# Last stage of a two-layer graph network: additions by TensorE in PSUM over eight banks

**Trace summary.** One profiled execution on the slowest core, in us unless ns is written; L12 is line 12 of the kernel. 1 busy time (PEld: TensorE's weight loads), 2 busy tenths in 40 slices (PEclk: granted clock), 3 DMA queues, 4 the chain that ended last, 5 costly groups with the idle time before them and its releaser, 6 DMA issues.

```text
span 1835.3 us, 57953 instructions
## 1 busy us (share of the span) xinstructions
PE 982.5 (54%) x16034; PEld 861.0 (47%) x16034; DVE 1393.5 (76%) x3746; ACT 907.0 (49%) x2770; POOL 1196.0 (65%) x1193
## 2 busy tenths in 40 slices
PE   0546777877777789376751455544444499300000
PEld 0335666766666778265541444444444488300000
DVE  2458999989889899899951454545554599699999
ACT  0277666666666433277772333333333323566663
POOL 0777777777777078555547777777777557744442
PEclk9978888888888999656675666666666699755555
DMA  2135555555455434266643444444444443233332
GB/s 59 37 66 116 123 129 122 126 119 124 117 119 121 107 94 103 85 198 204 201 167 73 103 101 110 100 109 101 109 101 108 100 111 103 79 103 112 105 112 81
DMA packets 278228, 204.61 MB, mean 111 GB/s; under 512 B 94470, under 2 KB 246461, under 8 KB 278142
## 3 DMA queue, kind: packets, MB, share of 16 engines
q1 hardware_dynamic: 238078, 167.44, 32.2%
q0 software_dynamic: 25088, 25.74, 8.3%
q10 hardware_dynamic: 14976, 10.39, 2.2%
HBM read 125.32 MB, written 77.73 MB: 111 GB/s over the span
## 4 chain that ended last, share of the span: by engine, by line
POOL 34%; DVE 22%; issue 21%; ACT 5%; PE 5%; DMA 4%; DVEq 3%; SPq 3%; POOLq 2%; ACTq 0%
POOL work L552 20%; POOL work L511 7%; POOL acc L302 6%; DVE work L1105 4%; DVE work L1090 3%; DMA work<-in_x 2%; DVE work L962 2%; PE bank L1161 2%; DVE work L1095 2%; DVEq L297 1%; DVE onehot L906 1%; DVE acc L1026 1%; ACT acc L640 1%; POOL work L540 1%; DVE work L963 1%
## 5 line engine op out<-in xcount | busy, mean ns | idle before, releaser
L1161 PE MATMUL bank<-steprow,onehot 128*128 128x65 bf16 (+1 forms) x14208 | 585.4, 207 | 315.7 <-DVE onehot L906 287.8
L1161 PEld LDWEIGHTS bank<-steprow,onehot 128*128 128x128 bf16 x14208 | 556.2, 107 | 344.8 <-DVE acc L302 190.6
L511 POOL DMA_INDIRECT work<-in_x,idx_now x392 | 425.0, 1084 | 166.4 <-issue 113.8
L552 POOL DMA_INDIRECT work<-hs_dram,idx_now x392 | 380.4, 970 | 132.8 <-issue 119.1
L906 DVE TENSOR_SCALAR onehot<-node_of,rel 128x512 bf16<-128x512 bf16 x768 | 254.6, 373 | 0.2 <-issue 0.2
L734 ACT ACTIVATE work<-work,ewe 128x64 f32<-128x64 f32 x392 | 98.9, 335 | 308.2 <-DMA work<-hs_dram,idx_now 308.2
L302 POOL TENSOR_TENSOR acc<-acc,work 128x260 f32 (+1 forms) x208 | 168.6, 810 | 118.5 <-ACT work L667 62.0
L934 DVE TENSOR_TENSOR work<-work 128x520 f32<-128x520 f32 x98 | 67.7, 691 | 233.5 <-ACT work L604 233.4
L302 DVE TENSOR_TENSOR acc<-acc,bank 128x260 f32 (+1 forms) x384 | 160.9, 419 | 60.2 <-issue 50.6
L927 DVE TENSOR_SCALAR onehot<-node_of,rel 128x512 bf16<-128x512 bf16 x416 | 200.7, 559 | 1.6 <-PE bank L1161 1.2
L667 ACT ACTIVATE work<-bank 128x260 f32<-128x260 f32 (+1 forms) x208 | 78.3, 385 | 157.2 <-PE bank L1161 126.0
(11 more groups left out here) (183 smaller groups left out, 1792.3 us busy)
## 6 DMA issues: line engine op xcount, KB each, us to landing
steprow<-rows_dram SPq DMA_DIRECT2D x488, 97.5 KB
rows_dram<-work SPq DMA_DIRECT2D x98, 390.0 KB, 3.8
x_dram<-work SPq DMA_DIRECT2D x49, 256.0 KB, 2.0
hs_dram<-work SPq DMA_DIRECT2D x49, 256.0 KB, 2.2
work<-x_dram SPq DMA_DIRECT2D x49, 256.0 KB, 2.7
work<-in_ef SPq DMA_DIRECT2D x97, 128.0 KB
work<-in_x SPq DMA_DIRECT2D x48, 256.0 KB, 2.8
out<-work SPq DMA_DIRECT2D x48, 256.0 KB, 2.2
```

The source lines that it names most:

```text
L511: nc.gpsimd.indirect_dma_start(g1[u][:, o:o + D], None, x[:, :], bass.IndirectOffsetOnAxis(ap=idx_now[u][:, n:n + 1], axis=0)).then_inc(s_ ...
L552: nc.gpsimd.indirect_dma_start(g3[u][:, n * D:(n + 1) * D], None, hs_d[:, :], bass.IndirectOffsetOnAxis(ap=idx_now[u][:, n:n + 1], axis=0) ...
L1161: last = T.matmul(u[:, q, 0:cols], onehot[:, n, t, q * P:(q + 1) * P], steprow[:, 4 * v + n, t, part, 0:cols], start=(t == 0 and part == 0 ...
```

**Timings so far.**

| what | value |
|---|---|
| median of 3 runs | 1833.46 us (1832.84 to 1834.75) |
| the profiled execution's own time | 1837.09 us |
| its span | 1835.3 us |
| DVE busy over the span | 1393.5 us (76%) |
| POOL busy over the span | 1196.0 us (65%) |
| PE busy over the span | 982.5 us (54%) |
| ACT busy over the span | 907.0 us (49%) |
| last stage, DVE busy from 1640 to 1690 us | 47.26 of 50 us |
| last stage, ACT busy from 1640 to 1690 us | 31.43 of 50 us |
| last stage, POOL busy from 1640 to 1690 us | 23.24 of 50 us |
| last stage, PE busy, granted clock | 0, 0.50 |

**Task.**

```python
# L1_gnn_ref, with x1 the output of the first normalisation
h = x1 @ W.T
out = segment_sum(h[src] * norm[:, None], dst) + bias     # self loops included
y = where(out > 0, out, prelu_w * out)
x2 = layernorm(x1 + y)                                      # over the 64 features, eps 1e-5
```

**Change tried.** The scaled sum is copied into one of eight PSUM banks by a matmul with the identity (f32); a matmul of a 3-row matrix of ones with the bias, split in three bf16 parts, adds the bias in the same bank. ScalarE takes relu(-v) from the bank. GpSimd forms (1 - s) relu(-v) + x1 in two instructions, and a second f32 matmul with the identity adds it to the bank. VectorE takes statistics from the bank and normalises in two instructions over the whole batch instead of eight, one per node: subtract the mean, multiply by the inverse deviation. VectorE's normalising step is five turns behind and stands ahead of the statistics, three turns behind. The bias parts are made once, before the gather of layer two. The loop bodies of these engines hold eight turns instead of four.

```diff
+ones3 = cb.take(P // 2, 3).bitcast(BF16)
+bias3 = cb.take(4 * D, 3).bitcast(BF16)
+v_p = bank[0:8]
...
 @block.gpsimd
-def add_bias(b, u, i):
-    pool.wait_ge(S["o_sc"], b + 1)
-    nc.gpsimd.tensor_tensor(nodes(b), nodes(b), b1r[...].broadcast_to([P, 8, D]), ALU.add).then_inc(S["o_b"], 1)
-def add_x1(b, u, i):
-    pool.wait_ge(S["o_y"], b + 1)
-    nc.gpsimd.tensor_tensor(nodes(b), nodes(b), xdt[u]..., ALU.add).then_inc(S["o_z"], 1)
-staged(pool, (4, add_x1, 2), (1, add_bias, 2))
+def with_x1(b, u, i):
+    pool.wait_ge(S["o_neg"], b + 1)
+    pool.wait_ge(s_x1in[u], 16 * (i + 1))
+    if not first(b):
+        pool.wait_ge(S["o_z"], b - 1)
+    nc.gpsimd.tensor_scalar(xdt[u % 2], xds[u % 2], omslo, None, ALU.mult).then_inc(S["o_t"], 1)
+    pool.wait_ge(S["o_t"], b + 1)
+    nc.gpsimd.tensor_tensor(xdt[u % 2], xdt[u % 2], xin[u], ALU.add).then_inc(S["o_y"], 1)
+staged(pool, (2, with_x1, 4))
...
 @block.scalar
-    act.wait_ge(S["o_b"], b + 1)
+    act.wait_ge(S["o_v"], b + 1)
-    nc.scalar.activation(xds[u]..., accn[:, bass.ds(8 * b, 8), 0:D], ACT.Relu, scale=-1.0).then_inc(S["o_neg"], 1)
+    nc.scalar.activation(xds[u % 2], v_p[u][:, :], ACT.Relu, scale=-1.0).then_inc(S["o_neg"], 1)
-staged(act, (6, inverse_deviation, 2), (2, negative_part, 2), (0, scale_sum, 2))
+staged(act, (5, inverse_deviation, 2), (2, negative_part, 8), (0, scale_sum, 2), turns=8)
...
 @block.vector
-def with_x1(b, u, i):
-    V.scalar_tensor_tensor(xdt[u % 2], xds[u % 2], omslo, xin[u], ALU.mult, ALU.add).then_inc(S["o_y"], 1)
 def statistics(b, u, i):
     dve.wait_ge(S["o_z"], b + 1)
     for n in range(BATCH):
-        last = V.bn_stats(stats[u][:, n, :], at(accn, BATCH * b + n)...)
+        last = V.bn_stats(stats[u % 2][:, n, :], v_p[u][:, n * D:(n + 1) * D])
...
 def normalise(b, u, i):
     dve.wait_ge(S["o_inv"], b + 1)
-    for n in range(BATCH):
-        last = V.tensor_scalar(x1s[u][:, n * D:(n + 1) * D], at(accn, BATCH * b + n)...,
-                               mv[u % 2][:, n, 0:1], inv[u % 2][:, n:n + 1], ALU.subtract, ALU.mult)
-    last.then_inc(S["o_out"], 1)
-staged(dve, (7, normalise, 4), (3, with_x1, 4), (5, statistics, 2))
+    V.tensor_tensor(y, v_p[u]..., mv[u % 2][:, :, 0].unsqueeze(2).broadcast_to([P, BATCH, D]), ALU.subtract).then_inc(S["o_cen"], 1)
+    dve.wait_ge(S["o_cen"], b + 1)
+    V.tensor_tensor(y, y, inv[u % 2].unsqueeze(2).broadcast_to([P, BATCH, D]), ALU.mult).then_inc(S["o_out"], 1)
+staged(dve, (5, normalise, 8), (3, statistics, 8), turns=8)
...
 @block.tensor
+def values(b, u, i):
+    pe.wait_ge(S["o_sc"], b + 1)
+    if not first(b, 8):
+        pe.wait_ge(S["o_cen"], b - 7)
+    T.matmul(v, ident, accn[:, bass.ds(8 * b, 8), 0:D], start=True, stop=False, skip_group_check=True)
+    T.matmul(v_p[u][:, :], ones3, bias3, start=False, stop=True, skip_group_check=True).then_inc(S["o_v"], 1)
+def residual(b, u, i):
+    pe.wait_ge(S["o_y"], b + 1)
+    T.matmul(v_p[u][:, :], ident, xdt[u % 2], start=False, stop=True, skip_group_check=True).then_inc(S["o_z"], 1)
+staged(pe, (3, residual, 8), (0, values, 8), turns=8)
```

More of the change, by code:

```diff
@@ L215, in gnn_kernel @@
         epst, omslo = cb.take(1), cb.take(1)
+        ones3 = cb.take(P // 2, 3).bitcast(BF16)
+        bias3 = cb.take(4 * D, 3).bitcast(BF16)
+        bparts = cb.take(D // 2).bitcast(BF16)
+        brest = cb.take(D)
+        bsel = cb.take(D)
         rows3_w = [cb.take(8 * R) for _ in range(2)]
@@ L233, in gnn_kernel @@
         rc_ready q_ready w_ready captured fix_row fix_pe fix_q fix_a fix_store deg_max dinv_sqrt z1 z z_sum z_cen z_sq
-        z_sum2 z_var z_std z_rstd x1_t x1_tc hsp hs_out hs_acc x1m p3_clear o_sc o_b o_neg o_y o_z o_st o_mv o_ln o_inv o_out""".split()
+        z_sum2 z_var z_std z_rstd x1_t x1_tc hsp hs_out hs_acc x1m p3_clear o_sc o_v o_neg o_t o_y o_z o_st o_mv o_ln o_inv o_cen o_out""".split()
         S = {n: sem("s_" + n) for n in names}
@@ L262, in uses, with staged @@
             return -(-(CHUNKS - u) // ring)
-        def staged(eng, *stages):
+        def staged(eng, *stages, turns=4):
             stages = [(*st, CHUNKS)[:4] for st in stages]
             deep = max(lag for lag, _, _, _ in stages)
-            assert all(lag + n >= CHUNKS // 4 * 4 for lag, _, _, n in stages)
-            head = (deep + 7) // 4
+            assert all(lag + n >= CHUNKS // turns * turns for lag, _, _, n in stages)
+            head = (deep + 2 * turns - 1) // turns
             def turn(c, r, i):
@@ L277, in turn @@
                         u = (r - lag) % ring
[L278 to L285, removed]
+                        f(c - lag, u, (turns // ring) * i + (r - lag - u) // ring)
+            for c in range(turns * head):
+                turn(c, c % turns, c // turns)
+            with eng.Fori(head, CHUNKS // turns) as i:
+                for r in range(turns):
+                    turn(turns * i + r if r else turns * i, r, i)
+            for c in range(CHUNKS // turns * turns, max(lag + n for lag, _, _, n in stages)):
+                turn(c, c % turns, c // turns)
         def at(ap, i, n=1):
@@ L555, in _ @@
             late_adds(ph[1])
-            def add_bias(b, u, i):
-                pool.wait_ge(S["o_sc"], b + 1)
-                nc.gpsimd.tensor_tensor(nodes(b), nodes(b), b1r[:, :].unsqueeze(1).broadcast_to([P, 8, D]), ALU.add).then_inc(S["o_b"], 1)
-            def add_x1(b, u, i):
-                pool.wait_ge(S["o_y"], b + 1)
+            def with_x1(b, u, i):
[3 more added lines that the diff above has]
+                    pool.wait_ge(S["o_z"], b - 1)
                 held(pool)
-                nc.gpsimd.tensor_tensor(nodes(b), nodes(b), xdt[u].rearrange("p (n f) -> p n f", f=D), ALU.add).then_inc(S["o_z"], 1)
-            staged(pool, (4, add_x1, 2), (1, add_bias, 2))
+                nc.gpsimd.tensor_scalar(xdt[u % 2], xds[u % 2], omslo, None, ALU.mult).then_inc(S["o_t"], 1)
+                pool.wait_ge(S["o_t"], b + 1)
+                nc.gpsimd.tensor_tensor(xdt[u % 2], xdt[u % 2], xin[u], ALU.add).then_inc(S["o_y"], 1)
+            staged(pool, (2, with_x1, 4))
         @block.scalar
@@ L748, in negative_part @@
             def negative_part(b, u, i):
-                act.wait_ge(S["o_b"], b + 1)
+                act.wait_ge(S["o_v"], b + 1)
                 if not first(b):
                     act.wait_ge(S["o_y"], b - 1)
-                held(act)
-                nc.scalar.activation(xds[u].rearrange("p (n f) -> p n f", f=D), accn[:, bass.ds(8 * b, 8), 0:D], ACT.Relu, scale=-1.0).then_inc(S["o_neg"], 1)
+                nc.scalar.activation(xds[u % 2], v_p[u][:, :], ACT.Relu, scale=-1.0).then_inc(S["o_neg"], 1)
             def inverse_deviation(b, u, i):
@@ L1064, in _ @@
             V.memset(epst, EPS)
+            V.memset(ones3, 1.0)
+            V.memset(bsel, 0.0)
+            link(V.tensor_copy(brest, b1r[:, :]))
+            for part in range(3):
+                link(V.tensor_copy(bparts, brest))
+                V.scalar_tensor_tensor(bsel, bparts, ident[:, part:part + 1], bsel, ALU.mult, ALU.add)
+                link(V.tensor_tensor(brest, brest, bparts, ALU.subtract))
+            V.tensor_copy(bias3.rearrange("p (n f) -> p n f", f=D), bsel[0:3, :].unsqueeze(1).broadcast_to([3, BATCH, D]))
             V.tensor_scalar(omslo, slo[:, 0:1], -1.0, 1.0, ALU.mult, ALU.add)
@@ L1074, in _ @@
             dve.wait_ge(ph[1]["added"], STEPS)
-            def with_x1(b, u, i):
[L1078 to L1081, removed]
-                V.scalar_tensor_tensor(xdt[u % 2], xds[u % 2], omslo, xin[u], ALU.mult, ALU.add).then_inc(S["o_y"], 1)
             def statistics(b, u, i):
                 dve.wait_ge(S["o_z"], b + 1)
-                if not first(b):
-                    dve.wait_ge(S["o_out"], b - 1)
+                held(dve)
                 for n in range(BATCH):
-                    last = V.bn_stats(stats[u][:, n, :], at(accn, BATCH * b + n)[:, :, 0:D].rearrange("p n f -> p (n f)"))
+                    last = V.bn_stats(stats[u % 2][:, n, :], v_p[u][:, n * D:(n + 1) * D])
                 last.then_inc(S["o_st"], 1)
@@ L1094, in statistics @@
                 for n in range(BATCH):
-                    last = V.bn_aggr(mv[u][:, n, :], stats[u][:, n, :])
+                    last = V.bn_aggr(mv[u % 2][:, n, :], stats[u % 2][:, n, :])
                 last.then_inc(S["o_mv"], 1)
@@ L1101, in normalise @@
                 if not first(b, 4):
-                    dve.wait_ge(s_outst[u], 16 * i)
+                    dve.wait_ge(s_outst[u % 4], 16 * (2 * i + u // 4))
                 held(dve)
-                for n in range(BATCH):
-                    last = V.tensor_scalar(x1s[u][:, n * D:(n + 1) * D], at(accn, BATCH * b + n)[:, :, 0:D].rearrange("p n f -> p (n f)"),
-                                           mv[u % 2][:, n, 0:1], inv[u % 2][:, n:n + 1], ALU.subtract, ALU.mult)
-                last.then_inc(S["o_out"], 1)
-            staged(dve, (7, normalise, 4), (3, with_x1, 4), (5, statistics, 2))
```

(15 more changed lines are left out.)

**Predicted.** VectorE was taken to bound the last stage: about 3.6 us a batch, summed as 49 x 3.65 = 179 us plus about 15 us of filling and emptying, 194 us for 246 us. That gave 1781 us, range 1762 to 1804.

**After the run.** The kernel now needs 3.6% less time.

The kernel after takes 1768.24 us (median of 4 runs, 1767.06 to 1771.37) against 1834.11 us for the kernel before beside it: a ratio of 0.9643, 95% interval 0.9626 to 0.9660, or 66 us less. The forecast was 1781 us, 1762 to 1804.

What follows compares the result with a forecast made beforehand.

Steps and rivals of the forecast that it cites:

- VectorE's own work: Last stage: VectorE bounds it, busy 47.65 of 50 us before; predicted 3.6 us a batch after the change.
- the x1 step: VectorE in the last stage: the step that joins x1 is taken away, about 0.75 us a batch.
- the eight normalising instructions: VectorE in the last stage: taken away, 83.4 us for 36 batches, 2.3 us a batch.
- the two passes that replace the eight: VectorE, last stage: 0.66 us each at plain-addition cost, a little more with a PSUM or broadcast operand: 1.5 us.
- waits on its own results: VectorE in the last stage: about 0.35 us a batch, counted within the 3.6 us.
- its last sum: Last stage: 49 x 3.65 = 179 us, plus about 15 us of filling and emptying: 194 us.
- The filling and emptying: Ends of the last stage: about 15 us, as the first statistics wait for a longer chain; about 10 us before.
- TensorE was forecast at 3.5 us a batch: Last stage: two f32 matmuls of 1.54 us each and a short one, less if steady work lifts the clock.
- The price at the low clock: TensorE in the last stage: 3.9 us a batch if the clock stays at 0.50.
- GpSimd was forecast at 2.4 us: Last stage: two operations a batch, 1.18 us each if the multiplication costs an addition.
- ScalarE was forecast at 3.0 us: Last stage: ScalarE keeps its work, 3.0 us a batch, 2.0 us of it in the scaling.
- The way to the other side: Last stage: low-clock TensorE and serial round through ScalarE, TensorE, GpSimd, over 5 us a batch, about 1845 us; slower: 0.03.

**Why the forecast held, and which term was too large.**

**What bounds the stage.** The forecast took VectorE's own work as what sets the last stage. That is right, and it is the main cause of the measured 66 us: a batch on VectorE went from 4.75 to 3.38 us, and 48 periods of that difference of 1.37 us are 66 us. VectorE waits on no other engine's semaphore in a steady stretch of 100 us, before or after the change. The runs bear it out from both sides: with the normalising step put back to eight instructions a batch the kernel took 1795.3 us, and with the x1 step back on VectorE and GpSimd idle 1789.7 us. With the multiplying pass left out it took 1753.0 us, and there ScalarE and GpSimd (39 of 40 us busy) became the bound.

**What the forecast did not see.** Not all of the time in which VectorE was busy was work. Instructions with their large operands in SBUF stood waiting for GpSimd's additions, and the profile counts such a wait as busy. At the end of the stage, where no addition of GpSimd delays it, a batch took 4.24 us in the kernel before, 3.79 us with only the merged step put into that kernel, and 3.14 us in the kernel after. So about 1.1 us of the 1.37 us a batch, some 53 us in all, are work that VectorE no longer has: about 0.45 us from merging the eight normalising instructions and about 0.65 us from the x1 step. The run with the x1 step back on VectorE and GpSimd idle agrees: its batch took 3.80 us, which is 3.14 us and the 0.66 us from the start of that step to the start of the next. The other 0.27 us, some 13 us in all, are shorter waits for GpSimd: about 0.5 us a batch before, 0.24 us after, the pauses of the loops included.

**The terms taken away and added.** The x1 step (about 0.75 us; measured 0.74 to 0.78) and the eight normalising instructions (2.3 us, of which 0.46 us were such waits) were right as durations. For the two passes that replace the eight the forecast said 1.5 us, and they took 0.66 and 0.87 us, 1.53 us. That agreement is partly luck: the forecast added a little for a PSUM or broadcast operand, which cost nothing or 0.03 us (0.66 and 0.69 us without a wait), and the place was taken by 0.18 us of waiting for GpSimd.

**The term that was mis-sized.** The forecast allowed VectorE 0.35 us a batch for waits on its own results. The gaps that such waits leave are 0.14 us ahead of the aggregation and 0.04 us ahead of the multiplying pass, and two overlaps of 0.08 us, where a group starts before the last one has ended, take most of that back: the instructions add up to 3.31 us and the period is 3.38 us, 0.07 us more. The forecast's terms add up to 3.60 us, and its last sum takes 3.65 us without a reason. Against 3.38 us that is 0.27 us too many, 13 us over 49 batches, and the forecast of 1781 us stood 13 us over the measured 1768 us. The filling and emptying, forecast as 15 us, measured 181.8 - 49 x 3.38 = 16 us.

**The other engines.** TensorE was forecast at 3.5 us a batch, 3.9 us at the low clock. It took 2.79 us, at a granted clock of 0.96 to 1.00, the 2.4 GHz level. The price at the low clock was too small. From 1590 to 1602 us, while the pipeline filled and TensorE was busy 11.8 of 12 us, the granted clock was 0.50, the 1.2 GHz level:

```profile
1590.11 2.04 PE L1271 MATMUL bank<-acc,kept 128*128 128x512 f32 x2 [11.34 <-issue]
1592.08 0.60 PE L1272 MATMUL bank<-work 3*128 3x512 bf16 x1
...
1597.87 2.08 PE L1276 MATMUL bank<-work,kept 128*128 128x512 f32 x2
```

L1271 and L1276 are the two f32 matmuls of a batch, L1272 is the bias. These add up to 4.7 us a batch, more than VectorE's 3.38 us. Had the clock stayed there, TensorE would have set the stage; an estimate of 49 x 4.7 + 16 = 246 us leaves nothing of the gain. After 1602 us the clock was 0.96 to 1.00, and each of the two f32 matmuls took about 1.12 us in the steady part. GpSimd was forecast at 2.4 us and took 2.89 us, as its multiplication by one number per partition took 1.62 us beside VectorE and 1.57 us with the multiplying pass left out, not the 1.18 us of an addition. ScalarE was forecast at 3.0 us and was busy 34.5 of 40 us, 2.9 us a batch. None of the three reached VectorE's period; GpSimd cost time only through the waits inside VectorE's multiplying pass.

**The way to the other side.** The forecast's strongest rival was a round through ScalarE, TensorE, GpSimd and TensorE run one after the other at over 5 us a batch, with TensorE held at the low clock. It did not come about: the clock rose, and after filling VectorE found its bank ready each time.

**Where the parts of the gain lie.** The merged step alone, with the sums in SBUF, took the kernel only to 1823.1 us, a gain of 14 us; on top of the other parts of the change it is worth 24 us (1795.3 us without it, 1768.2 us with it, corrected by the ratios to the kernel before on each chip, 0.9772 and 0.9643). The reason lies in where the operands are. From SBUF the subtracting pass took 1.19 us on average: all 43 passes that began during an addition of GpSimd ended 0.54 to 0.56 us behind it, and the six that met none took 0.66 to 0.69 us. From a PSUM bank it took 0.66 us, never over 0.69, with GpSimd at work. So putting the values in PSUM does more than move the additions to TensorE: it takes most of VectorE's large reads out of GpSimd's way. What is left of this is the multiplying pass, whose operands both lie in SBUF: 0.87 us beside GpSimd, 0.69 us with GpSimd idle. The values in PSUM without VectorE's other savings were not run by themselves.

The Trainium skill, page "SBUF — State Buffer", section "Who interferes with whom", states that a VectorE instruction with two SBUF inputs contends with a GpSimd instruction that reads SBUF, that one with at most one SBUF input (outside some faster modes) does not, and that the pair of ports which the two engines share is an exclusive lock. The traces here agree for the passes: two inputs in SBUF 691 to 1070 ns beside GpSimd and 691 to 694 ns alone, one input in SBUF and one in PSUM 653 to 692 ns beside GpSimd. The eight normalising instructions of the kernel before, with one large input in SBUF, waited beside GpSimd too (2.36 us for the eight against 1.84 us); whether they ran in such a mode no row shows.

**What to carry to other kernels.**

Where one engine runs back to back through a stage, count its time a batch from start to start of its instructions, and price a change by the instructions that it takes from that engine; what the gaps add is read from the same rows, less what the ends overlap. Busy time can hold waits: compare the shortest and the longest duration of a line, and where the engine beside it has nothing to do. On VectorE, for these shapes, two passes over a batch with a broadcast operand (1.35 us without a wait) beat eight short instructions (1.84 us), but a pass with two operands in SBUF waited for GpSimd's additions: put one operand in PSUM, or keep GpSimd idle at that time. When VectorE is relieved, look at once at the next two engines: here 0.47 us a batch were left until ScalarE and GpSimd were full.

**What the hardware showed that was not expected.**

- GpSimd's multiplication of 128x512 f32 by one number per partition took 1.56 to 1.58 us in the run without the multiplying pass, in which GpSimd waited only 5.8 us in all for another engine, and its addition of two such tiles 1.27 us: the operation with one large operand is the dearer. The starts of consecutive instructions there say the same: 1.65 us from the multiplication to the addition behind it (with the wait for its result), 1.24 us from the addition to the next multiplication.
- Reading the statistics' operand from PSUM instead of SBUF costs next to nothing: a median of 207 ns against 203 ns.
- The eight normalising instructions took 280 to 1217 ns each from SBUF in the kernel before, where some stood waiting for GpSimd, and 310 to 344 ns from a bank beside a working GpSimd: dearer at best, but without the long ones.
- A wait of VectorE for GpSimd does not show among the waits of the profile. It shows as a longer duration, with the end at a fixed distance (0.54 to 0.56 us for the subtracting pass) behind the end of GpSimd's instruction.
